# Halved ninth offsets and q, column-grouped denominators, fp32r biases, two-bank ScalarE passes and paired gate choice in a ViT block on eight cores

### What is the reference?

```python
h1 = relu(t @ W1 + b1)                      # 576 -> 64
s = sigmoid(h1 @ W2 + b2)                   # 64 -> 576
h = (t * s) @ W3 + b3                       # 576 -> 64
h = concat([cls_tok, h])                    # 3137 tokens of 64
u = rmsnorm(layernorm(h), w_norm1)
q, k, v = split(u @ w_qkv)                  # 8 heads of 8
q, k = elu(q) + 1, elu(k) + 1
z = 1 / (q . sum(k) + eps)                  # denominators
a = layernorm(h) + (q @ (k^T v) * z) @ w_out + b_out
h = h + a + rmsnorm(a, w_norm2)
y = layernorm(h)
logits = softmax(relu(y @ router_w1 + b) @ router_w2 + b)   # 6 experts
weights, chosen = softmax of the top 2
e_i = relu(relu(y @ ew1_i + eb1_i) @ ew2_i + eb2_i) @ ew3_i + eb3_i
out = h + sum over the chosen of weight * e_i
```

### What was edited?

- Ninth offset: its w2 product is no longer three fp32r products over 128 rows but four fp32 products over the four 64 x 64 quarters of the array, each on half of the pixels. w1 and w3 of the ninth offset are cut in the same way. q is computed by four such quarter products.
- Two-bank passes: tanh, the gating product, relu of the first expert layer, and the passes over k and v take both halves (two PSUM banks) in one instruction. The gating product is written in place of tanh's output.
- Denominators: the heads' sums go to four column groups of 32 rows with the tokens along the free axis. A product adds eps. The inverses are spread to channels by fp32r products with a 0/1 matrix in place of a copy by ScalarE and transposes.
- Biases: the attention's output bias is added by an fp32r product (a GpSimd pass before), and the experts' bias product is fp32r.
- Statistics: the means and eps of four small VectorE operations for each step are folded into the squares (scale and a 65th column); one small operation stays for u.
- Gates: the choice is made for two steps at once, in 20 operations of twice the width plus one to add up the logits of each step. All eight steps' gates go through DRAM; they are read back one pair of experts at a time, into four buffers.
- The constants loaded grow by 7 x 128 columns. The order of all engines, the PSUM banks and the extra waits are new.

```diff
-GATE_STEPS = 21
+GATE_STEPS = 20
+DRAM_STEPS = (1, 2, 3, 4, 5, 6, 7, 8)
+BATCH = 2
...
 def w2(s, m):
...
-                    else:
-
-                        mm = pe.matmul(bank(W2_B[s - 1][8], n), w, src, start=(term == 0), stop=(term == last_term))
-                        if term == last_term:
-                            mm.then_inc(s_done, 2)
+                else:
...
+                    for part in range(2):
+                        cols = slice(part * n // 2, (part + 1) * n // 2)
+                        for img in range(2):
+                            pe.matmul(ps[half((1 + img + part) % 2), b + part, 0:n // 2], w2_last[half(img), half(1 - img)],
+                                      h1[s % 2][half(img), cols], start=True, stop=True).then_inc(s_done, 1)
...
 def q_prod(r):
...
-                pe.matmul(bank(Q_B[r - 1], n), cst("wq"), u_a[:, 0:n], start=True, stop=True).then_inc(q_done, 1)
+                near = n // 2
+                for part in range(2):
+                    for img in range(2):
+                        to = (img + part) % 2
+                        pe.matmul(ps[half(to), Q_B[r - 1] + part, 0:near], cst("wq", 64 * img, 64 * img + 64)[half(img)],
+                                  u_a[half(img), part * near:(part + 1) * near], start=True, stop=True).then_inc(q_done, 1)
...
 def den_prod(t):
...
+                    dst = ps[span * k:span * (k + 1), DEN_B[t - 1], 0:tw]
+                    pe.matmul(dst, eps_w[:, :], ones[:, 0:tw], start=True, stop=False)
+                    pe.matmul(dst, k_m[image_of(t)][:, :], q_ring[t % Q_SLOTS][:, k * tw:(k + 1) * tw], start=False,
+                              stop=True).then_inc(den_done, 1)
...
 def inv_channels(t):
...
-                to_channels(INV_B[t - 1], inv_spread, t).then_inc(invc_done, 1)
...
+                    mm = pe.matmul(ps[:, INV_B[t - 1], k * even:(k + 1) * even], rows_w[0:rows, k * P:(k + 1) * P],
+                                   inv_parts[t % 2][0:rows, 0:even], start=True, stop=True)
...
+            def out_bias(t):
...
+                pe.matmul(groups(ps[:, WO_B[t - 1], :], tw, 2 * nt), share[:, 0:tw],
+                          bo_parts[:, :].unsqueeze(1).to_broadcast([P, 2 * nt, C]), start=True, stop=False)
...
 def gate_tanh(s, m):
...
+                    act.activation(pair(dst, n), ps[:, b:b + 2, 0:n], ACT.Tanh, bias=b2_half[:, m:m + 1],
+                                   scale=0.5).then_inc(th_set, 1)
...
 def gate_pixels(s, m):
...
+                if m < 4:
+                    t = by_tile(th[g % TH_SLOTS][:, 0:2 * n])
+                    dve.scalar_tensor_tensor(t, t, 1.0, x_pair(s, m), ALU.add, ALU.mult).then_inc(gated_set, 1)
...
-            def spread_gates(f):
+            def spread_gates(f, ep):
...
                 for top in range(2):
-                    rows = gates_d[f % 2][top:2 * E:2, 0:n]
-                    sp.dma_start(gate_sp[f % 2][half(top), :, 0:n],
-                                 rows.unsqueeze(0).to_broadcast([C, E, n])).then_inc(gate_loaded[f % 2], 16)
+                    rows = gates_d[f % 2][2 * ep + top:2 * E:E, 0:n]
+                    sp.dma_start(gate_sp[k % GS_SLOTS][half(top), :, 0:n],
+                                 rows.unsqueeze(0).to_broadcast([C, 2, n])).then_inc(gate_loaded[k % GS_SLOTS], 16)
```

More of the change, by code:

```diff
@@ L137 @@
[L137 to L143, removed]
-H1_B = (
[L145 to L152, removed]
+RAW = {"w2": (0, 4 * P), "w2_last": (4 * P, 5 * P), "ew1": (5 * P, 8 * P), "rows": (8 * P, 15 * P)}
@@ new lines @@
+RAW_W = 15 * P
+SPREAD_AT = NT_MAX * P
+SETUP_V, SETUP_POOL, SETUP_EB2, SETUP_W3, SETUP_G, SETUP_QKV, SETUP_KVO, SETUP_DEN = 1, 2, 3, 4, 6, 8, 9, 10
+W1_B = (2, 5, 7, 5, 7, 2, 3, 7)
+W3_B = (0, 1, 4, 2, 4, 4, 1, 3)
+XT_B = (5, 2, 5, 3, 1, 4, 1, 3)
+U_B = (2, 7, 6, 5, 5, 4, 1, 3)
+KVO_B = (4, 6, 3, 7, 5, 7, 0, 2)
+DEN_B = (7, 3, 7, 7, 7, 4, 7, 7)
+INV_B = (7, 6, 6, 3, 3, 0, 4, 4)
+WO_B = (2, 7, 0, 3, 2, 0, 3, 7)
+Y_B = (5, 4, 6, 0, 2, 1, 4, 1)
+RT_B = (7, 0, 0, 6, 1, 6, 4, 0)
+GT_B = (0, 3, 6, 6, 5, 2, 4, 2)
@@ L153 @@
+EO_B = (2, 2, 3, 0, 6, 7, 1, 7)
+OUT_B = (1, 4, 3, 0, 3, 7, 2, 0)
+KV_B = (3, 0, 3, 6, 5, 6, 4, 1)
+Q_B = (2, 4, 0, 0, 1, 4, 1, 2)
+KVJ_B = (3, 0)
+KVW_B = (1, 4)
+W2_B = (
+    (1, 3, 6, 3, 3),
+    (6, 2, 4, 6, 4),
+    (6, 3, 0, 6, 0),
+    (6, 2, 0, 5, 0),
+    (0, 4, 3, 0, 5),
+    (4, 0, 4, 5, 2),
+    (6, 5, 1, 1, 6),
+    (0, 5, 4, 6, 6),
+)
+H1_B = (
+    (3, 0, 2),
+    (3, 4, 2),
+    (0, 5, 3),
+    (4, 0, 4),
+    (3, 1, 5),
+    (1, 6, 0),
+    (0, 5, 3),
+    (2, 6, 4),
 )
 H2_B = (
-    (3, 7, 5, 4, 3, 0),
@@ L156 @@
[L156 to L162, removed]
-)
[L164 to L168, removed]
+    (7, 2, 6, 7, 0, 4),
+    (6, 7, 4, 5, 3, 4),
+    (3, 2, 3, 7, 2, 5),
+    (1, 0, 4, 6, 7, 5),
+    (0, 3, 1, 2, 7, 4),
+    (0, 1, 7, 6, 2, 3),
+    (1, 5, 0, 4, 7, 6),
@@ L171, in build @@
+    (0, 5, 7, 3, 0, 5),
+)
+GS_B = (
+    (),
+    (),
+    (),
+    (),
+    (),
+    (),
+    (),
+    (),
+)
 def build(nc, x, pack, raw_weights, gates_d, out):
@@ L222, in build @@
         kv_t = ring("kv_t", IMAGES, [C, C])
[L223 to L226, removed]
+        k_m = ring("k_m", IMAGES, [P, P // NT_MAX])
+        kv_o = ring("kv_o", IMAGES, [P, 2 * P])
+        inv, inv_high = ring("inv", 2, [P, TOP_TILE]), sb("inv_high", [P, TOP_TILE], F32R)
+        inv_parts = [sb(f"inv_parts{k}", [P, TOP_TILE + 1], F32R) for k in range(2)]
         q_s = sb("q_s", [P, N])
@@ L327, in x_view, with x_pair, pair, tiles_to @@
             return by_tile(x_tile[s % 2][:, at:at + nt * TILE])
[L329 to L335, removed]
+        def x_pair(s, m):
+            xc_, xr, _, _ = x_layout(s)
+            nt = tiles(s)
+            qw = W // nt
+            if m < 3:
+                rows = x_tile[s % 2][:, 0:2 * xc_[1]].rearrange("p (g r) -> p g r", g=2 * nt)
+                return rows[:, :, m * qw:m * qw + TILE]
+            return by_tile(x_tile[s % 2][:, xr[0]:xr[0] + 2 * nt * TILE])
+        def pair(ap, n):
+            return ap[:, 0:2 * n].rearrange("p (i n) -> p i n", i=2)
+        def tiles_to(s):
+            return sum(tiles(k) for k in range(1, s + 1))
+        def loads_to(f):
+            return sum(1 for k in DRAM_STEPS if k <= f and k % 2 == f % 2)
+        def slot_loads(f, ep):
+            k = 3 * (f - 1) + ep
+            return sum(1 for j in range(k + 1) if 1 + j // 3 in DRAM_STEPS and j % GS_SLOTS == k % GS_SLOTS)
+        def spreads_to(f):
+            return sum(3 for k in range(1, f + 1) if k not in DRAM_STEPS)
         def groups(ap, tw, n):
@@ L344, in per_channel, with batch_of, group_at, batch_size @@
             return cst(name)[0:tw].unsqueeze(1).to_broadcast([tw, n, C])
+        def batch_of(f):
+            return (f - 1) // BATCH
+        def group_at(f):
+            return sum(2 * tiles(k) for k in range(batch_of(f) * BATCH + 1, f))
+        def batch_size(b):
+            steps = range(b * BATCH + 1, (b + 1) * BATCH + 1)
+            return sum(2 * tiles(k) for k in steps), max(tile_tokens(k) for k in steps)
         block = ctx.enter_context(nc.Block())
@@ new lines, in relu1, with ew1_high @@
+            def relu1(f, ep):
+                nt, tw, n = size(f)
+                k = 3 * (f - 1) + ep
+                act.wait_ge(fh1_done, 2 * (k + 1))
+                if k >= F1_SLOTS:
+                    act.wait_ge(fh2_done, 4 * (k - F1_SLOTS + 1))
+                b = H1_B[f - 1][ep]
+                act.activation(f1[k % F1_SLOTS][:, :, 0:n], ps[:, b:b + 2, 0:n], ACT.Relu,
+                               bias=cst("eb1")[:, ep:ep + 1]).then_inc(f1_set, 1)
+            def ew1_high():
+                act.wait_ge(raw_loaded["ew1"], 16)
+                act.activation(ew1_parts[HIGH][:, :], raw("ew1"), ACT.Copy).then_inc(ew1_high_set, 1)
@@ new lines, in rows_high, with w2_high, bias_round @@
+            def rows_high():
+                act.wait_ge(raw_loaded["rows"], 16)
+                act.activation(rows_w[:, :], raw("rows"), ACT.Copy).then_inc(rows_set, 1)
+            def w2_high():
+                act.wait_ge(raw_loaded["w2"], 16)
+                act.activation(w2_parts[HIGH][:, :], raw("w2"), ACT.Copy).then_inc(setup_w2_high, 1)
+            def bias_round():
+                act.wait_ge(pack_loaded[3], 16)
+                act.activation(bo_high[:, :], cst("bo"), ACT.Copy).then_inc(boh_set, 1)
@@ L1344, in after @@
                 def after(n):
[L1345 to L1347 removed]
+                    dve.wait_ge(gate_step, GATE_STEPS * b + n)
+                order, top2, rows = cst("order")[0:tw, 0:w], g_shift[:, w:w + g], groups(g_all, tw, g)
                 if k == 0:
[L1349 to L1356 removed]
+                    dve.wait_ge(logit_set, BATCH * (b + 1))
+                    if b > 0:
+                        after(0)
+                    dve.tensor_reduce(one(g_max), grp(g_logit), AX_X, ALU.max).then_inc(gate_step, 1)
@@ L1384, in gates_part @@
```

(66 more changed lines are left out.)

1104 lines of the change are left out of this document (553 added, 551 removed), and 8 rows, old and new, of the table W2_B.

### What did one profiled run look like?

One profiled execution on the slowest core, in us unless ns is written; L12 is line 12 of the kernel. 1 busy time (PEld: TensorE's weight loads), 2 busy tenths in 40 slices (PEclk: granted clock), 3 DMA queues, 4 the chain that ended last, 5 costly groups with the idle time before them and its releaser, 6 DMA issues.

```text
span 260.5 us, 5020 instructions; the slowest of 8 cores (253.7 to 260.5 us)
## 1 busy us (share of the span) xinstructions
PE 224.2 (86%) x1624; PEld 122.3 (47%) x1624; DVE 179.7 (69%) x479; ACT 138.0 (53%) x308; POOL 121.8 (47%) x101
## 2 busy tenths in 40 slices
PE   2999989998999999599968968998987666899783
PEld 1356346544567556365644634763524143335231
DVE  1167546824567849779799957588899993985644
ACT  2267377936589719457684664444434544045220
POOL 0111676006410789999786282208988671032000
PEclk9999999999999999889999997999999955799898
DMA  6945230235005003000040280095810027929141
GB/s 151 264 166 169 90 134 3 67 129 190 4 3 195 4 0 107 3 0 0 4 109 3 67 165 4 3 193 118 162 30 15 22 74 145 196 58 203 48 107 53
DMA packets 11837, 22.50 MB, mean 86 GB/s; under 512 B 964, under 2 KB 9380, under 8 KB 11812
## 3 DMA queue, kind: packets, MB, share of 16 engines
q1 hardware_dynamic: 11812, 22.19, 33.5%
HBM read 20.43 MB, written 1.76 MB: 85 GB/s over the span
## 4 chain that ended last, share of the span: by engine, by line
PE 48%; DVE 14%; issue 11%; DMA 10%; POOL 7%; ACT 6%; SPq 1%; DVEq 0%; POOLq 0%; ACTq 0%
PE ps L434 7%; DMA x_tile<-x_rows 7%; PE ps L454 6%; PE ps L474 6%; PE ps L658 4%; DVE gh L1439 4%; PE ps L649 4%; PE ps L635 3%; DMA gate_sp<-gates_d 3%; POOL rms_b L1014 3%; ACT th L790 2%; PE ps L490 2%; PE ps L666 2%; PE ps L514 2%; PE ps L524 2%
## 5 line engine op out<-in xcount | busy, mean ns | idle before, releaser
L1151 DVE SCALAR_TENSOR_TENSOR gated<-th,x_tile 128x448 f32<-128x448 f32 (+1 forms) x72 | 40.1, 596 | 9.7 <-ACT th L790 9.2
L790 ACT ACTIVATE th<-ps,b_half 128x448 f32<-128x448 f32 (+1 forms) x72 | 38.0, 597 | 9.6 <-PE ps L454 8.2
L1439 DVE SCALAR_TENSOR_TENSOR gh<-ps,eb_neg,gate_sp 128x448 f32<-128x448 f32 (+1 forms) x48 | 27.8, 617 | 12.8 <-DMA gate_sp<-gates_d 4.6
L956 ACT ACTIVATE f<-ps,packed 128x448 f32<-128x448 f32 (+1 forms) x48 | 25.7, 586 | 20.6 <-PE ps L649 10.8
L434 PE MATMUL ps<-x_tile,packed 128*64 128x448 f32 (+1 forms) x128 | 27.7, 561 | 7.2 <-DMA packed<-pack 4.8
L474 PE MATMUL ps<-gated,packed 128*64 128x448 f32 (+1 forms) x128 | 26.8, 525 | 0.2 <-DVE gated L1151 0.2
L1014 POOL TENSOR_TENSOR rstd_u<-var_u,exponent 112x8 f32<-112x8 f32 (+1 forms) x8 | 12.3, 1534 | 31.0 <-DVE var_u L1171 30.9
L658 PE MATMUL ps<-gh,packed 128*64 128x448 f32 (+1 forms) x96 | 23.2, 571 | 2.1 <-DVE gh L1439 1.9
L649 PE MATMUL ps<-f,packed 64*64 64x448 f32 (+1 forms) x192 | 21.2, 527 | 2.1 <-ACT f L956 1.1
L1023 POOL TENSOR_TENSOR h_low<-h,h_high 128x448 fp32r<-128x448 f32 (+1 forms) x8 | 8.3, 1032 | 24.2 <-ACT h_high L778 17.5
L434 PEld LDWEIGHTS ps<-x_tile,packed 128*64 128x64 f32 x128 | 9.5, 154 | 19.7 <-issue 9.5
(11 more groups left out here) (149 smaller groups left out, 505.6 us busy)
## 6 DMA issues: line engine op xcount, KB each, us to landing
gate_sp<-gates_d SPq DMA_DIRECT2D x12, 672.0 KB, 7.8
x_tile<-x_rows SPq DMA_DIRECT2D x6, 672.0 KB, 6.4
x_tile<-x_rows SPq DMA_DIRECT2D x6, 560.0 KB, 5.0
gate_sp<-gates_d SPq DMA_DIRECT2D x4, 339.0 KB, 5.0
x_tile<-x_rows SPq DMA_DIRECT2D x4, 336.0 KB, 3.4
out<-out_t SPq DMA_DIRECT2D x12, 112.0 KB
packed<-pack SPq DMA_DIRECT2D x1, 630.0 KB, 12.0
gate_sp<-raw_weights SPq DMA_DIRECT2D x1, 320.0 KB, 8.3
```

The source lines that it names most:

```text
L790: act.activation(th[g % TH_SLOTS][:, 0:n], bank(W2_B[s - 1][u], n), ACT.Tanh, bias=b2_half[:, u // 2:u // 2 + 1], scale=0.5).then_inc(th_s ...
L956: act.activation(f1[k % 4][:, 0:n], bank(H1_B[f - 1][j], n), ACT.Relu, bias=cst("eb1")[:, j // 2:j // 2 + 1]).then_inc(f1_set, 1)
L1151: dve.scalar_tensor_tensor(by_tile(gated[g % GATED_SLOTS][:, 0:n]), by_tile(th[g % TH_SLOTS][:, 0:n]), 1.0, x_view(s, u), ALU.add, ALU.mul ...
L1439: dve.scalar_tensor_tensor(gh[k % 4][:, 0:n], bank(H2_B[f - 1][j], n), eb2_neg[:, j:j + 1], gate_sp[f % 2][:, j % 2 * (E // 2) + j // 2, 0 ...
```

### How fast was the old version?

| what | value |
|---|---|
| time, median of 3 runs | 263.06 us (262.47 to 263.5) |
| time of the profiled execution | 262.42 us |
| its span, slowest core (cores 253.7 to 260.5) | 260.5 us |
| TensorE (PE) busy | 224.2 us, 86% |
| VectorE (DVE) busy | 179.7 us, 69%, 479 instructions |
| ScalarE (ACT) busy | 138.0 us, 53%, 308 instructions |
| GpSimd (POOL) busy | 121.8 us, 47% |
| share of the chain that ended last | PE 48%, DVE 14%, issue 11%, DMA 10%, POOL 7%, ACT 6% |

### What happened to the run time?

Slower: a run takes 3.0% more time than it did.

The changed kernel took 271.79 us, median of 4 runs (270.93 to 284.08), against 263.28 us for the kernel before on the same chip (4 runs, 262.47 to 265.18). The ratio is 1.0302, with a 95% interval of 1.0225 to 1.0378: slower by 3%. In some executions, such as the one of 284.08 us, the cores of one die are granted a lower clock and take longer; the medians in this document include them, the ratios and their intervals leave them out. The profiled execution took 272.24 us, its slowest core 270.0 us (cores 262.2 to 270.0).

What follows compares the result with a forecast made beforehand. TensorE was taken to bound the kernel up to about 100 us, then TensorE and VectorE mixed; 263 less 5 (TensorE) less 9 (VectorE) gave 249 us, range 240 to 258.

Steps and rivals of the forecast that it cites:

- forecast gain of 14 us: Whole kernel: from 263 us, 5 us saved on TensorE and 9 us showing from VectorE, to 249 us.
- The end was counted as even: At the end: gates' spread holds the chain 8.38 us, first third sooner by pairs; twelve experts follow last gates; no net change.
- The other side: Paired choice and in-order queues leave TensorE waiting some 5 us four times, ending at 268 us; chance of slower 0.09.
- TensorE was to lose about 11 us, 5 of them before 100 us: TensorE's 224 us fall by about 11, roughly 5 of them before 100 us, where they count in full.
- the ninth offset's w2 product: TensorE: three products at 0.81 us a step become four side by side at about 0.4, saving some 3 us.
- the experts' bias: TensorE: the bias product falls from 0.95 us to an estimated 0.3 as one fp32r product, together 4 us.
- The output bias: TensorE: adding the attention's output bias by a product costs 2 us.
- The denominators: TensorE: denominators and inverses together save perhaps 3 us.
- VectorE was to lose 25 us, of which 9 show: VectorE's 180 us fall by 25, nearly all after 100 us; 9 show, since waits for GpSimd and data remain.
- The choice: VectorE's gate choice: 88 of 168 operations fall away, each with 0.16 us fixed cost, about 14 us.
- The small statistics operations: VectorE: fewer small statistics operations save about 6 us.
- The first stage's gating passes: VectorE: 32 fewer gating passes save about 5 us.

### Why was the prediction wrong?

The main cause of the 3%: at the end of the changed kernel the gates' way through DRAM lies bare on the path, where before most of it ran beside experts' work. Without that way (the gates neither written nor read back from step 3 on) the changed kernel took 262.75 us instead of 271.79, and its ratio to the kernel before fell from 1.0302 to 1.0043: 2.6%, or some 7 us by the ratios and 9.0 by the medians of two jobs. The same edit in the kernel before gave a ratio of 0.9941 (0.9871 to 1.0011), 1.6 us. The trip itself was measured end to end: from the copy of step 7's gates at 245.65 us over the save, an output store ahead in SyncE's queue, the issues of the read-back and the landing to VectorE's first pass that multiplies an expert's values with them at 253.80 us, 8.15 us, in which TensorE was busy for 2.50.

That accounts for two thirds of the loss, 2.0 of 3.0%. With the trip out of both, the changed kernel is still 1.0% longer, so the forecast gain of 14 us is missing beside it. The steps of the prediction, one by one:

- **The end was counted as even; this step failed.** The prediction saw both sides: the spread of the gates on the chain, of which the finer read-back brings the first third sooner, and twelve experts that now follow the last gates. It let them cancel without a look at what TensorE would have left to do meanwhile. Before, the gates of steps 7 and 8 were copied at 230.34 and 244.40 us, and in the 8.15 us behind each copy TensorE was busy for 8.15 and 7.00, with the experts of the step ahead. After, they came at 245.65 and 248.35, and TensorE was busy for 2.50 of the next 8.15 us. The finer read-back by itself, in the kernel before, gave a ratio of 0.9926, a little faster: so its part was judged in the right direction, and the missing cover was put at nothing.

The stretch from y of step 8 to the end of the span shows both parts of the loss. All numbers are from the windows of the slowest core's trace; idle is the length less TensorE's busy time.

| kernel | from, to (us) | length | TensorE busy | idle | granted clock |
|---|---|---|---|---|---|
| before | 236.60, 260.50 | 23.90 | 17.36 | 6.54 | 0.90 |
| after | 235.40, 270.00 | 34.60 | 23.44 | 11.16 | 0.79 |
| after, no trip | 233.96, 261.50 | 27.54 | 22.13 | 5.41 | 0.87 |
| after, step 7's gates early | 240.00, 269.90 | 29.90 | 22.72 | 7.18 | 0.79 |

The changed kernel needs 10.7 us more behind that y. Leaving the trip out returns 7.1 of them, as 5.75 us of idle time and 1.3 us of TensorE's busy time, the latter at a higher granted clock. The other 3.6 us are there without the trip too: TensorE has 4.8 us more work behind y of step 8 (22.13 against 17.36), in part since the new order puts first layers of step 7's experts behind it, which before lay ahead of it (36 products of first layers behind that y, busy 5.14 us, against 18 and 1.78).

- **The other side was near in size and half right in mechanism.** The prediction gave 0.09 to being slower: a paired choice that leaves TensorE waiting for gates some 5 us ahead of each of four pairs, which would end at 268 us. In the trace TensorE waited for such a pass 4.82 us ahead of step 5 and 5.90 ahead of step 7, and 1.0 us in the two other places. The wait ahead of step 5 did not reach the end: with and without the trip the copy of step 7's gates falls at 245.65 and 245.27 us. So one wait of four counts. That 268 lies near 271.79 is in good part luck: the gain that those waits were to eat was missing for other reasons, told below. Nor is the choice itself shown to cost more in pairs: with the trip out and the choice cut down, the changed kernel gives back 2.1% and the kernel before 3.4%, the second with an uncertainty of over 1%.

- **TensorE was to lose about 11 us, 5 of them before 100 us; the sum was mis-sized, the early part came.** By lines the saved terms were about right or low: the ninth offset's w2 product 9.2 to 4.5 us (4.7 saved, 3 predicted; the 0.81 us a step taken from the chain was less than the 9.2 / 8 that the lines give), q 7.0 to 4.5 (2.5, 3 predicted), the experts' bias 7.3 to 3.5 (3.8, 4 predicted). The others were wrong. The output bias added 3.8 us, not 2. The denominators grew from 6.3 to 7.3 us and the spread of the inverses from 4.2 to 5.5, where the prediction took 3 us off; and the products that prepare the bias weights grew from 1.2 to 3.1. The sum of these lines is a saving of 3.0 us instead of 11, and by the trace TensorE as a whole was busy 2.2 us longer (226.4 against 224.2), at a mean granted clock of 0.918 against 0.945 on the two slowest cores. Groups by line and form of the kernel after show these products (count, busy us, mean ns of one):

```profile
L530 PE MATMUL ps<-h,w_last 64*64 64x224 f32 x48 | 3.7, 375 | 0.0
...
L654 PE MATMUL ps<-inv_parts,rows_w 128*128 128x112 f32 x24 | 4.6, 325 | 1.0 <-DVE inv_parts L1360 1.0
...
L663 PE MATMUL ps<-bo_parts,share 128*112 128x512 f32 x6 | 3.1, 522 | 0.0
L642 PE MATMUL ps<-ones,eps_w 128*32 128x112 f32 x48 | 2.9, 312 | 1.3 <-ACT kv_o L973 0.8 <-DVE k_m L1342 0.6
L643 PE MATMUL ps<-q_ring,k_m 128*32 128x112 f32 x48 | 2.9, 304 | 0.0
L768 PE MATMUL ps<-gates_r,bias_w 128*128 128x448 f32 x6 | 2.8, 472 | 0.0
```

The denominators' new form needs two products for each group of heads (L642 for eps, L643 for the sum) and streams 112 columns where the old one streamed 16; each takes about 0.31 us where the old one took 0.25. That the total grew by only 1.0 us is due to their running side by side: 112 products of about 0.3 us are recorded in 7.3 us of busy time. A product that adds a constant is priced like any other.

In the window from 60 to 100 us TensorE was busy 39.17 us in both kernels, which says that it is full in both, not how far each has come. The first step's y tells that. ScalarE's pass for it, in the kernel after and in the kernel before:

```profile
104.53 0.35 ACT L1013 ACTIVATE y_high<-ps 128x226 fp32r<-128x226 f32 x1
```

```profile
109.14 0.36 ACT L912 ACTIVATE y_high<-ps 128x226 fp32r<-128x226 f32 x1
```

It came 4.6 us sooner, and up to it TensorE had been busy 94.44 us instead of 98.34. So nearly all of the 5 us predicted ahead of 100 us was there, and at y of step 6 the lead was 6.4 us (200.99 against 207.38). It was lost behind that.

- **VectorE was to lose 25 us, of which 9 show; its busy time fell by 10 and none of it showed at the end.** The choice fell from 38.2 to 23.0 us, 15.2, where 14 were predicted: right. The small statistics operations fell from 13.4 to 5.9 us, 7.5 where 6 were predicted. The first stage's gating passes fell only from 40.1 to 38.0 us, not by 5. Their two forms in the kernel after, and the reciprocal of the denominators:

```profile
L1260 DVE SCALAR_TENSOR_TENSOR th<-th,x_tile 128x896 f32<-128x896 f32 x24 | 26.7, 1135 | 12.3 <-ACT th L886 12.3
...
L1263 DVE SCALAR_TENSOR_TENSOR th<-th,x_tile 128x448 f32<-128x448 f32 x6 | 4.6, 763 | 1.4 <-ACT th L889 1.3
...
L1351 DVE RECIPROCAL inv<-ps 128x112 f32<-128x112 f32 x6 | 5.1, 850 | 0.4 <-PE ps L643 0.3
```

A pass of two banks takes 1135 ns against twice 666, and the ninth offset's pass has grown from 666 to 763. Reciprocals and their split into parts grew by 5.8 us (5.7 to 11.5), which the prediction did not have at all. (Records of one engine overlap: the groups add up to 197.7 us before and 182.0 after, the busy time is 179.7 and 169.7.)

Where the lead goes is read from the traces: at y of step 6 it is 6.4 us, and y of step 7, at 227.69 us against 217.55, is behind by 10.1. Before, VectorE began this y at 214.01 us, 2.4 us after the end of its last statistics operation for it (211.58). After, that operation ended at 216.11 us, but the pass for y stood in VectorE's order behind the six expert passes of step 5 and the addition that follows them, and began at 225.87. What the new order costs in all, and the 2.4% that remain with trip and choice both out of both kernels, was not isolated by a run of its own.

- **What stays open.** Making step 7's gates early (237.08 instead of 245.65 us, by an earlier y and separate choices) took away the wait ahead of step 7 and left the time at 272.78 us: y of step 8 and its gates slid back by 4.6 and 3.9 us, and step 8's trip was exposed. So taking the choices of steps 7 and 8 apart, and making only step 7's gates early, does not mend this order. The other way round, late gates alone slow the kernel before: with step 7's choice put behind step 8's logits its ratio was 1.0528, by two runs. It is shown that the trip costs the changed kernel 2.6%; in the kernel before it cost 0.6%, with an interval from nothing to 1.3%. That it is the lack of other work behind the last two steps' gates fits all runs but is argued. The old read-back with two transfers a step was not tried in the changed kernel, so what six cost there is not known. No order of the new parts that hides the trip was found.

The Trainium skill, page "DMA: Bandwidth & Descriptors", section "Two DMAs through the same engine are not ordered", says that the issuing engine has to wait on the first transfer's semaphore before it issues one that depends on it. The kernel is built so, and its trace shows the waits: SyncE waited 11.6 us in 7 places for `gates_d<-gates_c`. In the kernel with step 7's gates early, step 8's trip on the chain is a save of 1.27 us, then the issues, then a landing of 4.31 us, one behind the other.

### What carries over to other kernels?

A memory trip of some 8 us costs little while another step's work runs beside it (here 0.6%), and most of itself once nothing does (2.6%); before work is batched over two steps, look at the last two steps and ask what each engine has left to do when their results come. Time won in the middle is worth nothing if the order hands it back before the end (here a lead of 6.4 us, gone one step later): follow one event for each step (here the pass by which y is ready) through both traces, and see where the lead turns. Count added products and passes (a bias, an eps, a split into parts) at the mean duration of their nearest kin in the rows, not at their share of the arithmetic.

### What did the runs show of the hardware that was not expected?

Issuing a read-back took SyncE 0.57 to 0.61 us each, so the six of a step held its queue for 3.8 us (212.36 to 216.19), and the two issues of an output store (0.33 and 0.42 us) stood ahead of step 7's. A third of the old transfer (672 KB, 7.8 us from issue to landing in the median) took 5.1 us (224 KB), not a third of the time. On VectorE an operation of the choice on 48 columns took 208 ns and on 96 columns most took 250 to 260, but a two-bank gating pass saved only 15% of two single ones. Its reciprocals took 348, 550 and 850 ns on 32, 64 and 112 columns, 6.3 ns for each further column. A column-grouped fp32 product of 112 columns on a quarter of the array's columns took 312 ns on average, and the fp32r product of the output bias, with 512 columns, 522.
